# Decoder layer on one core: value and output projections of the cross-attention applied separately instead of fused, and routing steps moved within the iteration

### What does this kernel compute?

```python
# x: (64, 64, 128); context: (64, 64, 96); 16 heads of 64
x = layernorm(x + self_attention(x))                 # not touched, except that weights are prepared during it

q = (x @ Wq), k = (context @ Wk), v = (context @ Wv) # split into heads (b, h, 64, 64)
attn = softmax((q @ k.T) * 64 ** -0.5)
out = (attn @ v) joined over heads @ Wo + bo
x = layernorm(x + out)

scores = x @ Wr.T + br                               # 8 experts, the best 2 of (scores + biases_N) are taken
y = sum over the 2 experts of weight * expert(x)     # silu-gated, 128 -> 2 x 256 -> 128
x = layernorm(x + y)
```

### What does the change do?

- Wv and Wo stay apart. `vo_product` and its rounding are gone from the start; Wv is split into high and low parts like the other weights (two more slices of 512 columns), and Wo is loaded in iteration 1 of self-attention, together with a copy whose halves are exchanged.
- `b_v` makes 1,024 value columns per tile, all four chunks (two per tile) in the odd iteration and all evicted by ScalarE. `b_o` multiplies the values by the attention weights, `b_oT` evicts the result to `OT`, and `b_y` projects it by Wo into two banks, with 64x64 weights on the four quadrants.
- `b_add_y` adds the two banks and the residual in two steps; the bias is added to the residual ahead of it on GpSimd. It stands first in VectorE's iteration.
- The router's products move from the end of TensorE's iteration to its middle. VectorE reads them (`score_add`, `score_shift`, `where_sum`) in mid iteration, and the long routing steps stay after the softmax sums.

```diff
-        def b_u(copy, eng, t, p, c):
-
-
-            eng.wait_ge(b["u"], NVO * t + c + 1)
-            if later(t, 2):
-                eng.wait_ge(b["y"], t - 1)
-            blocks, h = HVO, c // 2
-            lo = (c % 2) * blocks
-            for s in range(PB):
-                u = copy(VBD[h * SEQ:(h + 1) * SEQ, p, s, lo:lo + blocks, :],
-                         bank[CHUNK_BANK[c]][s * SEQ:(s + 1) * SEQ, :].rearrange("k (a d) -> k a d", a=blocks))
-            u.then_inc(b[f"u{c}"], 1)
+        def b_v(copy, eng, t, c):
+
+
+            p, h = c // 2, c % 2
+            eng.wait_ge(b["v"], 2 * t + c + 1)
+            if later(t + p, 2):
+                eng.wait_ge(b["o"], 2 * (t + p - 1))
+            for n in range(PB):
+                v = copy(VBD[h * SEQ:(h + 1) * SEQ, p, n, :, 0:DH],
+                         bank[CHUNK_BANK[c]][n * SEQ:(n + 1) * SEQ, :].rearrange("k (a d) -> k a d", a=NBLK))
+            v.then_inc(b[f"v{c}"], 1)
+
+        def b_oT(copy, eng, t, h):
+
+            eng.wait_ge(b["o"], 2 * t + h + 1)
+            if later(t, 1):
+                eng.wait_ge(b["y"], 2 * t)
+            copy(OT[:, :, h * SEQ:(h + 1) * SEQ], bank[4 + h][:, :].rearrange("d (a q) -> d a q", a=NBLK))\
+                .then_inc(b[f"oT{h}"], 1)
 
...
+            def add_bo(t):
+                if t == 0:
+                    pool.wait_ge(w_cross, 16)
+                pool.wait_ge(b["xs"], t + 1)
+                nc.gpsimd.tensor_tensor(X[:, t, :], X[:, t, :], bo_sb[:, :], ALU.add).then_inc(b["xb"], 1)
+
...
-            act.dma_start(xwvT_sb[:, :, :], xwvT).then_inc(w_vo, 16)
-            act.dma_start(xwo_sb[:, :, :], xwo).then_inc(w_vo, 16)
...
+                if isinstance(i, int) and i == 1:
+                    act.dma_start(xwo_sb[:, :, :], xwo).then_inc(w_xo, 16)
+                    act.dma_start(xwo_swap[0:DH, :, :], xwo[DH:P, :, :]).then_inc(w_xo, 16)
+                    act.dma_start(xwo_swap[DH:P, :, :], xwo[0:DH, :, :]).then_inc(w_xo, 16)
...
                 stage_of(lambda t, q: b_exp(t, q, 0), i, p, 1)
                 if pair:
                     b_q(i, 1)
-                if p == 1 and has(i):
-                    b_u(nc.scalar.copy, act, i - 1, 0, 0)
                 stage_of(lambda t, q: b_pT(t, q, 1), i, p, 2)
                 stage_of(lambda t, q: b_exp(t, q, 1), i, p, 1)
+                if pair:
+                    b_q(i, 2)
+                    b_q(i, 3)
+                for h in range(2):
+                    stage_of(lambda t, q: b_oT(nc.scalar.copy, act, t, h), i, p, 2)
                 if p == 1 and has(i + 1):
                     load_ctx(i + 1)
                 if pair:
-                    b_q(i, 2)
-                    b_q(i, 3)
                     b_k(nc.scalar.copy, act, i, 0)
                     b_k(nc.scalar.copy, act, i, 2)
-                if p == 1 and has(i):
-                    b_u(nc.scalar.copy, act, i - 1, 0, 2)
+                if fresh:
+                    for c in range(4):
+                        b_v(nc.scalar.copy, act, i - 1, c)
                 if (g := due(i, T_at)) is not None:
                     route_T(g)
-                if p == 1 and has(i):
-                    for c in (0, 1, 2, 3):
-                        b_u(nc.scalar.copy, act, i, 1, c)
...
-            def b_add_y(t, p, bk=1):
-                dve.wait_ge(b["y"], t + 1)
-                V.tensor_tensor(r1[:, :], bank[bk][:, 0:D], X[:, bass.ds(t, 1), :].rearrange("q a d -> q (a d)"),
-                                ALU.add).then_inc(b["r"], 1)
+            def b_add_y(t, p):
+                dve.wait_ge(b["y"], 2 * (t + 1))
+                dve.wait_ge(b["xb"], t + 1)
+                if later(t, 1):
+                    dve.wait_ge(b["rb"], t)
+                V.tensor_tensor(r1[:, :], bank[4][:, 0:D], X[:, t, :], ALU.add).then_inc(b["r"], 1)
+                dve.wait_ge(b["r"], t + 1)
+                if later(t, 2):
+                    dve.wait_ge(b["x2"], t - 1)
+                V.tensor_tensor(r2[:, p, :], bank[1][:, 0:D], r1[:, :], ALU.add).then_inc(b["rb"], 1)
 
             def b_stats(t, p):
-                dve.wait_ge(b["r"], t + 1)
-                V.tensor_tensor(r2[:, :], r1[:, :], bo_sb[:, :], ALU.add).then_inc(b["rb"], 1)
                 dve.wait_ge(b["rb"], t + 1)
-                V.bn_stats(st3[:, :], r2[:, :]).then_inc(b["z1"], 1)
+                V.bn_stats(st3[:, :], r2[:, p, :]).then_inc(b["z1"], 1)
...
+                fresh = p == 1 and has(i)
+                stage_of(b_add_y, i, p, 3)
+                stage_of(lambda t, q: b_max(t, q, 0), i, p, 1)
                 if p == 0 and i <= T:
                     stage_of(b_tail_b, i, p, 4)
-                stage_of(lambda t, q: b_max(t, q, 0), i, p, 1)
                 if pair:
                     c_lo(i, 0)
                     c_lo(i + 1, 1)
@@ -1150,16 +1157,14 @@
                     x_lo2(i + 1, 0)
                     x_lo2(i + 2, 1)
                 stage_of(lambda t, q: b_max(t, q, 1), i, p, 1)
-                if p == 1 and has(i):
-                    stage_of(b_add_y, i, p, 3)
-                    b_u(V.tensor_copy, dve, i - 1, 0, 1)
-                    stage_of(b_sum, i, p, 1)
-                    b_u(V.tensor_copy, dve, i - 1, 0, 3)
-                    stage_of(b_stats, i, p, 3)
-                else:
-                    stage_of(b_add_y, i, p, 3)
-                    stage_of(b_stats, i, p, 3)
-                    stage_of(b_sum, i, p, 1)
+                if (g := due(i, scores_at)) is not None:
+                    score_add(g)
+                    score_shift(g)
+                if (g := due(i, places_at)) is not None:
+                    where_sum(g)
+                stage_of(b_stats, i, p, 3)
+                stage_of(b_sum, i, p, 1)
+                if not fresh:
                     stage_of(b_tail_b, i, p, 3)
                 if pair:
                     b_k(V.tensor_copy, dve, i, 1)
@@ -1170,14 +1175,11 @@
                 if i == 1:
                     body(T + 3, 1)
                 if (g := due(i, scores_at)) is not None:
-                    score_add(g)
-                    score_shift(g)
                     score_top(g)
                     pick_which(g)
                     pick_mask(g)
                     pick_count(g)
                 if (g := due(i, places_at)) is not None:
-                    where_sum(g)
...
-            def vo_product():
-                pe.wait_ge(w_vo, 32)
-                for c in range(NVO):
-                    r = slice(c % 2 * DH, (c % 2 + 1) * DH)
-                    for k in range(HVO):
-                        blk = 2 * k + c // 2
-                        m = M(bank[4 + c][0:CD, k * D:(k + 1) * D], xwvT_sb[r, blk, :], xwo_sb[r, blk, :],
-                              start=True, stop=True)
-                    m.then_inc(b["vo"], 1)
...
-            def b_uv(t, p, c):
-                if p:
-                    pe.wait_ge(b[f"u{c}"], t)
-                else:
-                    pe.wait_ge(b[f"kT{c}"], t // 2 + 1)
-                    if c == 3:
-                        pe.wait_ge(b["xlo"], T if isinstance(t, int) and t + 2 >= T else t + 4)
-                three(bank[CHUNK_BANK[c]][:, :], cT_hi[:, p, :], cT_lo[:, p, :], vo_hi[:, c, :], vo_lo[:, c, :])\
-                    .then_inc(b["u"], 1)
+            def b_v(t, c):
+                p, h = c // 2, c % 2
+                pe.wait_ge(b[f"kT{c}"], t // 2 + 1)
+                if c == 3:
+                    pe.wait_ge(b["xlo"], min(t + 4, T))
+                cols = slice(h * HW, (h + 1) * HW)
+                three(bank[CHUNK_BANK[c]][:, :], cT_hi[:, p, :], cT_lo[:, p, :], xwv_hi[:, cols], xwv_lo[:, cols])\
+                    .then_inc(b["v"], 1)
...
-            def b_y(t, p, bk=1):
+            def b_o(t, p):
                 pe.wait_ge(b["pT"], 2 * (t + 1))
-                for c in range(NVO):
-                    pe.wait_ge(b[f"u{c}"], t + 1)
-                if later(t, 1):
-                    pe.wait_ge(b["r"], t)
+                for h in range(2):
+                    pe.wait_ge(b[f"v{2 * p + h}"], t // 2 + 1)
                 for k in range(NBLK):
-                    for s in range(PB):
-                        m = M(bank[bk][s * SEQ:(s + 1) * SEQ, 0:D], PT[:, k * P + s * SEQ:k * P + (s + 1) * SEQ],
-                              VBD[:, p, s, k, :], start=(k == 0), stop=(k == NBLK - 1))
-                m.then_inc(b["y"], 1)
+                    for h in range(2):
+                        r = slice(h * DH, (h + 1) * DH)
+                        for s in range(PB):
+                            half = s if h == 0 else 1 - s
+                            m = M(bank[4 + h][half * DH:(half + 1) * DH, k * SEQ:(k + 1) * SEQ], VBD[r, p, s, k, 0:DH],
+                                  PT[r, k * P + s * SEQ:k * P + (s + 1) * SEQ], start=True, stop=True)
+                        if k == NBLK - 1:
+                            m.then_inc(b["o"], 1)
+
+            def b_y(t, p):
```

(130 more changed lines are left out.)

2 lines of the change are left out of this document (removed).

### What did one profiled run look like?

One profiled execution on the slowest core, in us unless ns is written; L12 is line 12 of the kernel. 1 busy time (PEld: TensorE's weight loads), 2 busy tenths in 40 slices (PEclk: granted clock), 3 DMA queues, 4 the chain that ended last, 5 costly groups with the idle time before them and its releaser, 6 DMA issues.

```text
span 877.7 us, 26495 instructions
## 1 busy us (share of the span) xinstructions
PE 784.1 (89%) x9237; PEld 653.4 (74%) x9237; DVE 629.7 (72%) x1898; ACT 594.1 (68%) x1444; POOL 452.5 (52%) x440
## 2 busy tenths in 40 slices
PE   3799999999999988999999999999998867778776
PEld 3577787878777767888887888888886857778752
DVE  3877787878788757778787878787888556445535
ACT  2677888888788756677677777776775464455535
POOL 5467676776767732222535353535343555644443
PEclk9899999999999999999999999999999999979999
DMA  8499999000000000000000000000001455556636
GB/s 283 81 157 159 159 159 123 2 0 0 0 0 0 2 1 7 7 7 7 27 11 28 9 25 12 22 15 23 15 22 54 139 169 179 170 161 201 200 108 234
DMA packets 69505, 65.30 MB, mean 74 GB/s; under 512 B 5689, under 2 KB 54972, under 8 KB 69280
## 3 DMA queue, kind: packets, MB, share of 16 engines
q1 hardware_dynamic: 62592, 51.42, 28.8%
q0 software_dynamic: 4736, 10.12, 3.4%
q10 hardware_dynamic: 2080, 2.49, 0.9%
HBM read 35.88 MB, written 28.58 MB: 73 GB/s over the span
## 4 chain that ended last, share of the span: by engine, by line
PE 50%; issue 19%; POOL 12%; DVE 7%; ACT 6%; DMA 3%; another core or an unknown queue 2%; SPq 1%; POOLq 0%; DVEq 0%; ACTq 0%
PE bank L1687 7%; PE bank L1791 6%; PE bank L1487 6%; PE bank L1489 5%; PE bank L1488 5%; POOL rq L530 5%; PE bank L1662 3%; PE bank L1675 3%; POOL PR L535 3%; PE bank L1801 2%; PE bank L1563 2%; PE bank L1571 2%; PE bank L1781 2%; ACT VBD L391 1%
## 5 line engine op out<-in xcount | busy, mean ns | idle before, releaser
L391 ACT COPY VBD<-bank 64x512 f32<-64x512 f32 x192 | 111.2, 579 | 28.5 <-PE bank L1489 25.8
L567 POOL TENSOR_TENSOR PR<-PR,rL 128x1024 f32<-128x1024 f32 x32 | 60.8, 1901 | 115.6 <-DVE rL L1114 115.4
L530 POOL TENSOR_TENSOR rq<-ssq,mhalf 128x17 f32<-128x17 f32 x32 | 99.2, 3100 | 15.8 <-DVE ssq L963 15.3
L627 POOL DMA_INDIRECT zbuf<-PT,KT x71 | 69.8, 983 | 69.8 <-ACT PT L889 44.7
L535 POOL TENSOR_TENSOR PR<-PR,rL 128x1024 f32<-128x1024 f32 x32 | 60.9, 1904 | 82.3 <-DVE rL L994 82.3
L1417 DVE SCALAR_TENSOR_TENSOR stage<-bank,b_now,early 128x128 f32<-128x128 f32 x142 | 43.1, 346 | 59.8 <-ACT early L881 34.5
L1791 PE MATMUL bank<-xT,w_now 128*128 128x128 f32 x568 | 82.3, 291 | 3.6 <-DMA w_now<-in_wl 1.8
L619 POOL DMA_INDIRECT xbuf<-xg,slot x64 | 65.1, 1017 | 34.4 <-DVE xg L1283 21.9
L881 ACT ACTIVATE early<-bank,b_now 128x128 f32<-128x128 f32 x142 | 44.4, 366 | 53.1 <-PE bank L1791 38.4
L1791 PEld LDWEIGHTS bank<-xT,w_now 128*128 128x128 f32 x568 | 73.7, 203 | 4.9 <-issue 4.8
L1687 PE MATMUL bank<-VBD,PT 128*64 128x128 f32 x1024 | 64.6, 280 | 2.9 <-ACT PT L797 2.9
(11 more groups left out here) (243 smaller groups left out, 2308.0 us busy)
## 6 DMA issues: line engine op xcount, KB each, us to landing
w_now<-in_wl SPq DMA_DIRECT2D x71, 256.0 KB
xbuf<-blank SPq DMA_DIRECT2D x1, 17160.0 KB, 120.4
KT<-xbuf SPq DMA_DIRECT2D x71, 65.0 KB
VBD<-zbuf SPq DMA_DIRECT2D x4, 512.0 KB, 4.9
out<-X SPq DMA_DIRECT2D x8, 256.0 KB, 2.3
cT<-in_ctxT ACTq DMA_DIRECT2D x16, 96.0 KB, 1.9
zbuf<-PT,KT POOLq DMA_INDIRECT x71
wl_sb<-in_wl POOLq DMA_DIRECT2D x1, 1024.0 KB, 9.3
```

The lines of the kernel that those rows point to most:

```text
L391: u = copy(VBD[h * SEQ:(h + 1) * SEQ, p, s, lo:lo + blocks, :], bank[CHUNK_BANK[c]][s * SEQ:(s + 1) * SEQ, :].rearrange("k (a d) -> k a d" ...
L530: nc.gpsimd.tensor_tensor(rq[:, :], ssq[:, :], mhalf[:, 0:HEADS + 1], ALU.pow).then_inc(a["pow"], 1)
L627: nc.gpsimd.indirect_dma_start(out=zbuf, out_offset=at, in_=yb[:, t % YB, :], in_offset=None, bounds_check=K2 * TOK - 1, oob_is_err=False) ...
```

### How long did it take before?

| | before |
|---|---|
| median of 3 runs | 880.92 us (879.97 to 881.27) |
| profiled execution, own time | 879.42 us |
| its span in the profile | 877.7 us |
| TensorE matmul busy | 784.1 us (89%) |
| TensorE weight load busy | 653.4 us (74%) |
| VectorE busy | 629.7 us (72%) |
| ScalarE busy | 594.1 us (68%) |
| GpSimd busy | 452.5 us (52%) |
| mean granted TensorE clock | 0.98 |

### What did the forecast say?

The prediction took the tensor engine, busy 38.1 of 40 us in cross-attention, plus short waits, as the bound. Minus 0.2 us per pair (3 us in all) and 2 us at the start gave 876 us, between 864 and 890.

### Did it help?

The kernel now needs 1.2% more time.

The changed kernel takes 891.17 us (887.07 to 894.86, 10 runs) against 880.44 us (877.99 to 886.14, 10 runs) for the kernel before: a ratio of 1.0121, 95% interval 1.0093 to 1.0148. It is slower by 10.7 us, and outside the range given. The profiled execution took 892.05 us.

The account below looks back on a forecast made before the run.

Parts of the forecast that it names:

- per pair minus 0.2 us, or 3 us in all: Cross-attention, 16 pairs of consecutive iterations: tensor work, new waits and idle time taken up sum to this gain.
- 0.6 us of open waits for a pair: Iteration with the values: projection follows the product after one 0.7 us value chunk, two 0.60 us evictions first; plus 0.6 us.
- values: Cross-attention tensor work: 12 of 24 value matmuls per pair go, starting 0.24 us apart, 2.8 us less.
- new product: Cross-attention: two attention-times-values products per pair, 1.16 us each plus a short gap, plus 2.5 us.
- value product, then projection: Cross-attention: projection replaces the 1.97 us value product, twice the matmuls on four quadrants, at about the same time.
- waits ahead of transposes: Cross-attention: earlier VectorE and ScalarE steps take about 0.5 us of the roughly 1 us idle per pair.
- The fear that four quadrants would not carry the projection: Cross-attention projection, four quadrants instead of two halves: might take 0.4 us longer per tile, part of the slower case.
- The start: Query weights' load: 0.9 MB of other weights no longer beside it, where the tensor engine idled 3.86 us; 2 us gained.
- The losing case that was named: Cross-attention: projection 0.4 us longer per tile, late evictions unhidden; plus 1.2 us per pair, 897 us; slower given 0.30.

### Why was the prediction wrong?

The main cause of the measured outcome is the end of the cross-attention stage. In its last two tiles, product, evictions and projection follow each other with nothing in between, and the last tile's transposes wait for an addition that stands behind feed-forward work. The tensor engine's stretch there, from the second half of tile 30's transposes to the router's last transposes, grew from 17.46 to 28.48 us, while the stage up to its last score product took 342.47 and 342.38 us. From start to next start in the two timelines, 10.9 of these 11.0 us are:

| tensor engine, tiles 30 and 31 together, us | before | changed | difference |
|---|---|---|---|
| new product | 0 | 4.95 | +5.0 |
| open waits ahead of the projection | 0 | 2.52 | +2.5 |
| wait for the addition | 0 | 1.37 | +1.4 |
| value product, then projection | 5.42 | 6.49 | +1.1 |
| feed-forward's first layer right behind them | 1.97 | 2.98 | +1.0 |

At mid-stage length the two products would be 2.3 us; the 3.9 us of open waits are the new exposure, and the remaining 4.7 us are steps that ran longer than in mid stage or before.

With the last two tiles' product and its evictions shortened to an eighth, feed-forward matmuls moved in between and the addition moved forward, the kernel took 881.68 us where the changed kernel took 891.35 us and the kernel before 880.17 us. With the two moves alone, and all of the work kept, the ratio to the kernel before was 1.0076 (1.0049 to 1.0103) and the stretch 23.98 us, for 1.0121 (1.0093 to 1.0148) and 28.48 us. With the same product and evictions put into the last two tiles of the kernel before, that kernel went from 886.88 to 894.28 us.

**The step that failed** is the sum "per pair minus 0.2 us, or 3 us in all". It took the 16 pairs as alike. In mid stage most of an eviction hides behind the next projections of keys or values; behind the last tiles there are none, so that a new step with a round trip through ScalarE costs its whole latency. The forecast reckoned 0.6 us of open waits for a pair and nothing for the end; the last pair had 3.9 us of open waits, and the stretch that ends with it grew by 11.0 us.

**The middle of the stage was about right**, term by term. Steps of the tensor engine over 12 pairs, each counted from its start to the next start, from the timelines of both kernels (392 to 655 us):

| us over 12 pairs | before | changed | per pair | forecast per pair |
|---|---|---|---|---|
| values | 73.5 | 41.9 | -2.6 | -2.8 |
| new product | 0 | 27.1 | +2.3 | +2.5 |
| value product, then projection | 43.7 | 45.1 | +0.1 | 0 |
| score product | 33.6 | 37.1 | +0.3 | 0 |
| waits ahead of product and projection | 1.4 | 6.3 | +0.4 | +0.6 |
| waits ahead of transposes | 6.2 | 2.2 | -0.3 | -0.5 |

The fear that four quadrants would not carry the projection was unfounded: its shortest instance takes 1.77 us, that of the value product before 1.90 us. What was not foreseen is that the score product, the projection and the new product often take longer than their shortest instance, in all by 16.2 us over these pairs where it was 7.4 us before, 0.7 us more per pair. Part of it shows as idle time that ends in "issue". The waits view of the changed kernel, 340 to 660 us (who waited for what: us, times, longest; L1649 is the score product, L1675 the new product, L1691 the projection):

```profile
PE bank L1649 <- issue: 4.4, 11, 0.4
PE bank L1675 <- ACT PT L806: 3.6, 4, 1.0
PE bank L1691 <- ACT arena L396: 2.8, 6, 0.5
PE bank L1691 <- issue: 2.5, 8, 0.3
```

and of the kernel before, where L1662 is the score product and L1675 the transposes:

```profile
PE bank L1675 <- ACT PT L797: 5.6, 6, 0.9
PE bank L1662 <- issue: 3.2, 10, 0.4
```

So the stage gained 0.1 us where 3 us were forecast, a small miss.

**The start** gave 0.8 us by the first score product of cross-attention, not 2. The wait ahead of the first query product was 3.86 us before and 3.87 us after, although 0.9 MB of weights no longer load beside it: the reason given for that term was wrong. The row that it went by already named what ended the wait, VectorE's low part of the tokens (`xT_lo`), and no load.

**The losing case that was named** had a projection 0.4 us longer per tile and evictions that come late in every pair, plus 1.2 us per pair and 897 us; with the 2 us at the start its terms add up to 898 us. The late evictions were the right mechanism in the wrong place: ahead of product and projection the waits grew by 0.4 us per pair in mid stage, and by 2.5 us over the last two tiles. The longer projection did not come in mid stage, so the time came out on the side of that case without its sum. The 0.6 us of open waits per pair that the sum reckoned is also 0.5 us by its own terms, two evictions of 0.60 us less a value chunk of 0.7 us.

**What stays open.** Ahead of that stretch, the gathered rows for the feed-forward reach the tensor engine later: 7.50 us after the last score product for 5.33 us before. It was 5.3 us in both traces with the routing order of before (also with the product put in), and 6.1 to 8.4 us in all six with the new one, so it goes with the change; what sets it was not tried.

Part of the 11.0 us is the granted clock, which fell to the 1.2 GHz level once the tensor engine had stood waiting for those rows, 2.40 us before and 4.50 us after. The windows view has it, first of the kernel before, then of the changed one; the third number from the end is the clock as a share of 2.4 GHz:

```profile
680.00:684.00 4.00, 4.00 (x43) 3.76 (x40) 1.94 (x5) 2.59 (x5) 2.27 (x3) 0.62 0.44 144
```

```profile
684.00:688.00 4.00, 3.71 (x65) 3.41 (x65) 1.93 (x7) 2.54 (x5) 2.11 (x3) 0.50 0.00 0
```

Tile 30's projection took from 684.29 to 687.91 us at that level, twice a mid-stage one; its counterpart before took 3.59 us for 1.97 us, so for these two the clock makes little of the difference. The changed kernel has a second fall that the kernel before does not have. It comes for tile 31, after the tensor engine had waited 1.37, 0.80 and 1.16 us and for the gaps in between; the kernel before had the full clock at its tile 31:

```profile
688.00:692.00 4.00, 4.00 (x50) 3.83 (x47) 1.40 (x7) 0.96 (x4) 2.61 (x3) 1.00 0.24 64
```

```profile
696.00:700.00 4.00, 2.46 (x64) 2.22 (x63) 0.00 (x0) 1.26 (x3) 0.18 (x1) 0.86 0.06 18
700.00:704.00 4.00, 4.00 (x41) 3.67 (x34) 0.57 (x3) 0.83 (x3) 0.00 (x0) 0.71 0.05 5
```

There the projection took 2.87 us where the value product before took 1.90 us, and the first layer behind it 1.64 us for 1.00 us. With tile 30's product (1.98 us for 1.16 us in mid stage) and the first layer behind its projection (1.34 us for 0.97 us), about 2.8 of the 11.0 us is an estimate, from these lengths, of what the lower clock makes. No run took it away alone; with the product shortened and both moves made, the second fall is gone together with the waits.

Tile 31's product took 2.97 us, 1.8 us over its mid-stage length, with gaps of 0.22 to 0.37 us inside it. The length of the program alone does not make these gaps: the product took 1.16 us when it was put into the kernel before, but also 1.09 us in the changed kernel with the two moves, whose program is as long. They stood in all three traces in which the whole product came behind transposes that had waited 1.4 to 1.5 us for the addition. What makes them stays open.

### What carries over to other kernels?

A change to a software pipeline has two prices, one per repetition and one for its drain; read the drain from its own rows, and ask of each new step what will run beside it when no next tile is there. A new round trip between two engines is free only as long as the first of them has other work. When a bank gets a second use, look for who frees it and what stands ahead of that in its engine's order, above all where two stages meet.

### What did the runs show of the hardware?

Matmuls on the four 64x64 quadrants ran side by side even when all four accumulate over eight blocks in two banks: 64 records of 128 columns, about 0.28 us each, took 1.77 us, where 32 records on two column halves took 1.90 us. The Trainium skill, "TensorEngine Tiling (Array Packing)", section "Tiling Modes", lists 64x64 as four independent tiles; the trace agrees, with 0.028 us per record (1.77 us over 64).

The records of the instruction queue (q8 on the page) rose from 58 to 80, and their volume from 0.95 to 1.31 MB, as matmuls rose from 9,237 to 12,085; the tensor engine's idle time ending in "issue" in the rows of score product and projection rose with them, from 3.2 us to 6.9 us between 340 and 660 us. That one causes the other was not tried. The Trainium skill, "Runtime: NRT & Kernel Launch", section "Instruction fetch mechanics", says that instructions are refilled in blocks of 16 KiB and that this is mostly hidden; 0.36 MB over 22 records agrees with the block's size, and no run here shows how much of it was hidden.
